# Gathers at another place in the period, another order for the first group, and fewer DMAs for the values

## The chip, the cores and the metric

One core of one Trainium2 chip runs the kernel. The metric is the device time of one execution in microseconds (us). Five engines work side by side, each with its own list of instructions in a fixed order: TensorE (PE; its weight loads are shown as PEld), VectorE (DVE), ScalarE (ACT), GpSimd (POOL) and SyncE (SP), which here only issues DMAs. They wait for each other with semaphores.

## What is computed

A decoder layer over 32 sequences of 64 tokens, 512 wide: attention with a cache, attention over a context, and a small gated feed-forward part, each followed by a normalisation. The change lies in the first attention:

```python
k_sel = k_cache[block_idx].reshape(-1, NKV, HD)     # 16 blocks of 32 positions, 8 groups, 128 wide
v_sel = v_cache[block_idx].reshape(-1, NKV, HD)
k_full = jnp.concatenate([k_sel, k[0]], axis=0)     # 512 cached and 64 new positions
v_full = jnp.concatenate([v_sel, v[0]], axis=0)
scores = jnp.einsum('bhld,bhtd->bhlt', qh, k_full) / math.sqrt(HD)
attn = jax.nn.softmax(scores, axis=-1)
out = jnp.einsum('bhlt,bhtd->bhld', attn, v_full)   # 32 heads; 4 heads share a group
```

The reference also turns queries and new keys by one rotation (all tokens stand at one position); the kernel turns the cached keys back instead (`rotate`). The tile `rkv` holds the gathered keys and, when they are turned, the gathered values.

## The kernel before

All products are made in three terms, with each operand split in a high part (ACT copies it to a shorter type) and a low part (POOL or DVE subtracts). The first attention runs in 64 periods k = 0 to 63; k = 4 g + c belongs to sequence of groups g (0 to 15, two halves of the tokens with 8 groups each), and c counts 0 to 3. Periods -2 and -1 only prepare. In each engine's program the loop over k writes the order out by hand; a loop step k does values and projection of k, part of the scores and softmax of k + 1, and the queries and first scores of k + 2.

PE (L1808): `values(k)` first (L1781: 18 blocks of keys, 3 terms, 4 quarters of 32 rows; 216 small matmuls with 216 weight loads), then scores, queries and projections with 288 or 512 columns, and one small task per period for the next group: new keys at c = 0, transposed cached keys at c = 1, new values at c = 2. `values(k)` waits for POOL's `low(8k+7)`, and for the values' loads `in_va` and `in_vb` when a group begins.

POOL (L738): the low parts of the softmax (`low`, L726), of the weights (L484) and of the outputs (`out_low`, L731). Ahead of the step's splits it issues, for groups 1 to 7, the gathers of cached keys at c = 0 and of cached values at c = 1 (four indirect DMAs each, L701, from 512-byte rows), and at c = 2 `values_low` (L717).

SP (L603): weights come through three slots of `raw`, each load waiting for the split of the third load before it. For a new group SP stores the split values to memory (`keep_values`, L567: 4 DMAs for the high and 4 for the low part), stores keys and new values (`keep_new`), and loads values into a ring `vh`, `vl` of 22 blocks, copied to all four 32-row quarters, since each quarter works on its own queries: 4 early blocks (`early_values`, at c = 2) and 14 late ones (`late_values`, at c = 3, when the last `values` of the old group is done). A load of blocks is 4 DMAs of 32 rows for each part (L543). Groups 8 to 15 load what groups 0 to 7 stored. ACT stores the softmax's row sums (`kept_r`, L909) and loads them back spread over 128 rows (L917).

For the first group, the order on SP is: indices, five tiles of x and wq, the rotation's constants, more weights; then at k = -1 `keep_values(0)`, x for the sums (`load_x`, 2 MB), `keep_new(0)`, and, when these stores have landed, the loads of the values.

Of the kernel before, what the change touches and what calls it, by code (L numbers as in the profile page):

```python
# [17 lines left out]
G = 8  # L18
# [138 lines left out]

def out_bank(k, t):
    return 3 if k == GROUPS - 1 and t == 3 else O_BANK[f"w{t}"]
# [29 lines left out]
def task(k):  # L189

    if k == -2:
        return []
    if k == -1:
        return [("vn", 0)]
    g, c = divmod(k, 4)
    return [({0: "kn", 1: "kT", 2: "vn"}[c], g + 1)] if g < G - 1 and c < 3 else []
# [53 lines left out]
def decoder_kernel(nc, xt, x, ctxt, fcos, fsin, wq_v, wk_v, wv_v, wo_v, k_cache, v_cache, block_idx,  # L250
                   wq2_v, bqk_in, wkv2_v, wo2_v, xbo, fw_v, fb, fa_v, fB, fp, out):
    with ExitStack() as top:
# [7 lines left out]
        def pair(name, shape, scope=top):  # L260
# [6 lines left out]
        bi = block_idx.rearrange("(k a) -> a k", a=4)  # L267
# [24 lines left out]
        in_kt, in_va, in_vb, out_kv, out_v, out_x, out_r, in_r = (  # L292
            sig(n, 16) for n in ("in_kt", "in_va", "in_vb", "out_kv", "out_v", "out_x", "out_r", "in_r"))
# [18 lines left out]
        of_sp = (in_idx, in_cst, in_kt, in_va, in_vb, out_kv, out_v, out_x, in_bqk, *in_x, *in_raw, *in_first)  # L312
# [13 lines left out]
        with ExitStack() as one:  # L326
# [11 lines left out]
            cosb = sb("cosb", [128, 64], F32, one)  # L338
            sinb = sb("sinb", [128, 64], F32, one)
            ccol = sb("ccol", [128, 2], F32, one)  # L340
# [126 lines left out]
        def low_on_dve(kind, n):  # L467
            return (kind == "wo2" and n % 2 == 1) or (kind == "x" and n % 2 == 0) or (kind, n) == ("wq", 0)
# [41 lines left out]
        def sync_program(sp):  # L510
# [24 lines left out]
            def load_values(n, b0, b1, sem, event):  # L535

                b = b0
                while b < b1:
                    s = (KB * n + b) % VSLOTS
                    m = min(b1 - b, VSLOTS - s)  # L540
                    for dst, src in ((vh, kept_v[0]), (vl, kept_v[1])):
                        for a in range(4):
                            sp.dma_start(f(dst[32 * a:32 * a + 32, s:s + m, :]),  # L543
                                         src[n % G][:, b:b + m, :]).then_inc(sem(event), 16)
# [12 lines left out]
            def load_keys(n):  # L557
                gate.wait_ge(s_done, 32 * (n - 1))
                for dst, src in ((kTh, kept_k[0]), (kTl, kept_k[1])):
                    sp.dma_start(f(dst[:, n % 2, :]), src[n % G]).then_inc(in_kt(n), 16)  # L560

            def keep_values(g):
                gate.wait_ge(kv_hi, ("v", 1, g))
                gate.wait_ge(pool_low, ("v", g))
                for dst, src in ((kept_v[0], krot), (kept_v[1], rkv)):
                    for a in range(4):
                        sp.dma_start(dst[g][:, a:16:4, :], src[32 * a:32 * a + 32, :, :]).then_inc(out_v(("v", g)), 16)  # L567

            def keep_new(g):
                gate.wait_ge(tile_lo, ("kT", g))  # L570
                gate.wait_ge(tile_lo, ("kn", g))
                for dst, src in ((kept_k[0], kTh), (kept_k[1], kTl)):
                    sp.dma_start(dst[g], f(src[:, g % 2, :])).then_inc(out_kv(("k", g)), 16)
                gate.wait_ge(tile_lo, ("vn", g))
                for dst, src in ((kept_v[0], vnh), (kept_v[1], vnl)):
                    for a in range(2):
                        sp.dma_start(dst[g][:, 16 + a, :], f(src[32 * a:32 * a + 32, :])).then_inc(out_kv(g), 16)
                gate.wait_ge(out_v, ("v", g))
                gate.wait_ge(out_kv, g)

            for a in range(4):
                sp.dma_start(bidx[32 * a:32 * a + 32, :], bi[a:a + 1, :].to_broadcast([32, 4]),
                             allow_slow_non_contiguous=True).then_inc(in_idx("blocks"), 16)
            for a in FIRST[:5]:
                load(*a)
            sp.dma_start(cosb[:, :], fcos.to_broadcast([128, 64])).then_inc(in_cst("cos"), 16)
            sp.dma_start(sinb[:, :], fsin.to_broadcast([128, 64])).then_inc(in_cst("sin"), 16)
            for i, v in enumerate((fcos, fsin)):
                sp.dma_start(
                    ccol[:, i:i + 1], v.rearrange("a (d o) -> (a d) o", o=1).unsqueeze(1).to_broadcast([64, 2, 1]),  # L590
                    allow_slow_non_contiguous=True).then_inc(in_cst("all"), 16)
            for a in FIRST[5:10]:
                load(*a)
            at = 0
# [3 lines left out]
            for i in (10, 11):  # L598
                wait_split(gate, *FIRST[i - 10])
                load(*FIRST[i])  # L600
            sp.dma_start(bqk[:, :], bqk_in).then_inc(in_bqk("bqk"), 16)

            for k in range(-1, GROUPS):  # L603
# [5 lines left out]
                while at < min(end_of_next, first_of_next + 3):  # L609
                    load_one(at)  # L610
                    at += 1
                fresh = 0 if k == -1 else g + 1 if c == 2 and 0 <= g < G - 1 else None
                if fresh is not None:
                    keep_values(fresh)
                if k == -1:
                    for a in FIRST:
                        wait_split(gate, *a)
                    for p in range(2):
                        load_x(p, 0)
                while at < end_of_next:  # L620
# [64 lines left out]
        def gpsimd_program(pool):  # L685
# [1474 lines left out]
```

## Time and profile before

| | us |
|---|---|
| median of 3 runs (lowest, highest) | 3016.27 (3014.52, 3018.03) |
| the profiled execution | 3017.59 |
| its span, first to last instruction | 3015.8 |
| PE busy | 2859.4 (95%) |
| PE weight loads busy | 2566.4 (85%) |
| DVE, ACT, POOL busy | 1836.0, 1503.5, 1487.3 |
| PE on the chain that ended last | 57% of the span |
| mean granted clock of PE | 0.976 |

The first attention takes the span up to about 1790 us, and the change touches that part alone. A busy PE is not a PE at full clock: the granted clock is read beside it, by stretch. In the views below, "idle before" or a name in brackets after an arrow tells what ended an engine's wait; "issue" means that nothing the profile shows was waited for.

### The profile page before, as it was taken

The page shows a single profiled execution, that of the slowest core. Times are in us where ns is not written, and L with a number is a line of the kernel's source. Part 1 is how long each engine was busy: PE and PEld are TensorE (multiplying, and loading weights), DVE is VectorE, ACT ScalarE, POOL GpSimd, SP SyncE. Part 2 cuts the span into 40 slices and gives each one's busy share as a digit, 9 for nine tenths or more (in the row PEclk, how much of TensorE's full clock was granted, in tenths as well). Part 3 has the DMA queues.
Part 4 walks back from the last instruction along what each step waited for, and adds up shares of the span by engine and source line. Part 5 has one row for each costly group of instructions (what it writes and reads, how often), then busy time and mean ns, then how long its engine had stood idle before and what let it go on. Part 6 is the DMA issues. An engine that isn't in the chain of part 4 may idle for free.

```text
span 3015.8 us, 68202 instructions
## 1 busy us (share of the span) xinstructions
PE 2859.4 (95%) x28800; PEld 2566.4 (85%) x28800; DVE 1836.0 (61%) x3289; ACT 1503.5 (50%) x3202; POOL 1487.3 (49%) x1261
## 2 busy tenths in 40 slices
PE   4899999999999999999999989999999999999997
PEld 3788788788788888888888879999999999999986
DVE  4566556566566666666666665655555556555566
ACT  4455555555466555665565544543334444333344
POOL 5566666666667666666666662121213312121124
PEclk8899999999999999999999999999999999999999
DMA  4233132232232423122222222111112111111101
GB/s 145 59 84 87 60 91 73 70 91 67 75 102 74 142 78 84 52 83 77 83 60 75 72 86 63 32 46 32 46 32 57 53 32 41 37 46 32 29 18 56
DMA packets 108874, 197.98 MB, mean 66 GB/s; under 512 B 25112, under 2 KB 35608, under 8 KB 108568
## 3 DMA queue, kind: packets, MB, share of 16 engines
q1 hardware_dynamic: 88856, 154.81, 18.1%
q10 hardware_dynamic: 17664, 34.61, 3.5%
q8 instruction: 227, 3.72, 0.5%
q0 software_dynamic: 2048, 4.20, 0.5%
q14 instruction: 79, 0.65, 0.1%
HBM read 176.78 MB, written 16.78 MB: 64 GB/s over the span
## 4 chain that ended last, share of the span: by engine, by line
PE 57%; DVE 24%; ACT 7%; issue 7%; POOL 2%; DMA 1%; ACTq 1%; SPq 1%; DVEq 0%; POOLq 0%
PE big L1689 25%; PE bank L1689 13%; PE bank L1781 12%; DVE nmx L1303 7%; DVE P L1309 5%; PE big L1781 5%; DVE xacc L1331 3%; DVE rall L1325 3%; DVE qTl L1298 2%; ACT qTh L844 2%; PE big L1761 2%; ACT P L889 2%; ACT oTh L904 1%; ACT pth L898 1%; ACTq L909 1%
## 5 line engine op out<-in xcount | busy, mean ns | idle before, releaser
L726 POOL TENSOR_TENSOR ptl<-P,pth 128x576 fp32r<-128x576 f32 x512 | 723.7, 1432 | 228.5 <-ACT pth L898 227.8
L889 ACT ACTIVATE P<-big,nmx 128x576 f32<-128x576 f32 x512 | 378.8, 740 | 324.0 <-DVE nmx L1303 319.3
L1781 PE MATMUL bank<-pth,vh 32*128 32x256 f32 x2304 | 382.8, 299 | 63.1 <-issue 32.7
L1309 DVE STREAM_TRANSPOSE P<-P 128x576 f32<-128x576 f32 x512 | 386.3, 764 | 72.5 <-ACT P L889 72.5
L1781 PE MATMUL bank<-pth,vl 32*128 32x256 f32 x2304 | 377.8, 295 | 4.2 <-issue 4.2
L1303 DVE TENSOR_REDUCE nmx<-big 128x1 f32<-128x576 f32 x512 | 376.6, 746 | 4.4 <-PE big L1761 2.9
L1781 PE MATMUL bank<-ptl,vh 32*128 32x256 f32 x2304 | 376.0, 294 | 3.2 <-issue 3.2
L898 ACT ACTIVATE pth<-P 128x576 fp32r<-128x576 f32 x512 | 347.2, 681 | 48.5 <-DVE P L1309 47.4
L1781 PE MATMUL big<-pth,vh 32*128 32x256 f32 x2304 | 364.0, 301 | 4.8 <-issue 4.4
L1781 PE MATMUL big<-pth,vl 32*128 32x256 f32 x2304 | 357.3, 294 | 5.7 <-issue 5.7
L1781 PE MATMUL big<-ptl,vh 32*128 32x256 f32 x2304 | 356.4, 294 | 2.1 <-issue 2.1
L1781 PEld LDWEIGHTS bank<-pth,vh 32*128 32x128 f32 x2304 | 269.4, 201 | 78.5 <-issue 75.1
L731 POOL TENSOR_TENSOR oTl<-rall,oTh 128x256 fp32r<-128x256 f32 x256 | 183.4, 738 | 247.6 <-ACT oTh L904 247.6
L1325 DVE TENSOR_TENSOR rall<-bank,rall 128x256 f32<-128x256 f32 x128 | 48.3, 419 | 411.5 <-PE big L1781 411.5
L804 POOL TENSOR_TENSOR P<-P,sm 128x512 f32<-128x512 f32 x64 | 66.8, 1045 | 456.1 <-DVE sm L1524 456.1
L904 ACT ACTIVATE oTh<-rall 128x256 fp32r<-128x256 f32 x256 | 93.6, 412 | 396.4 <-DVE rall L1325 396.4
L1689 PE MATMUL big<-yTh,wqTl 128*128 128x256 f32 x1008 | 285.4, 283 | 0.0
L1689 PE MATMUL big<-yTl,wqTh 128*128 128x256 f32 x1008 | 285.3, 283 | 0.0
L1689 PE MATMUL big<-yTh,wqTh 128*128 128x256 f32 x1008 | 285.1, 283 | 0.0
L1781 PEld LDWEIGHTS bank<-ptl,vh 32*128 32x128 f32 x2304 | 269.4, 201 | 5.7 <-issue 5.7
L1781 PEld LDWEIGHTS bank<-pth,vl 32*128 32x128 f32 x2304 | 269.1, 201 | 5.6 <-issue 5.6
L1781 PEld LDWEIGHTS big<-pth,vh 32*128 32x128 f32 x2304 | 249.0, 201 | 11.4 <-issue 11.4
(282 smaller groups left out, 9183.6 us busy)
## 6 DMA issues: line engine op xcount, KB each, us to landing
rall<-kept_r ACTq DMA_DIRECT2D x64, 512.0 KB
raw<-in_wo SPq DMA_DIRECT2D x64, 256.0 KB, 2.8
raw<-in_wq SPq DMA_DIRECT2D x62, 256.0 KB, 2.8
raw<-in_xWq SPq DMA_DIRECT2D x33, 256.0 KB, 2.8
raw<-in_xWo SPq DMA_DIRECT2D x32, 256.0 KB, 2.8
rawb<-in_xWo SPq DMA_DIRECT2D x32, 256.0 KB, 2.7
rawb<-in_xWq SPq DMA_DIRECT2D x31, 256.0 KB, 2.7
vh<-kept_vh SPq DMA_DIRECT2D x28, 224.0 KB, 4.0
```

What stands on the lines that cost most here:

```text
L726: pool.tensor_tensor(third_columns(ptl, i), blocks_of(i), f(third_columns(pth, i)), ALU.subtract).then_inc(p_low(i), 1)
L731: pool.tensor_tensor(out_quarter(ol[:, :, :], a), rall_quarter(a), f(out_quarter(oh[:, :, :], a)), ALU.subtract).then_inc(o_low((k, a)), 1)
L804: pool.tensor_tensor(pv, pv, sm2[:, :].unsqueeze(2).to_broadcast([128, 8, 64]), ALU.mult).then_inc(p_norm((2, n)), 1)
L889: act.activation(P[:, i % PSLOTS, :].rearrange("p (k n) -> p k n", k=2), ps_s[i % 2][:, :, 0:HALF], ACT.Exp, bias=nmx[:, i % 8:i % 8 + 1], ...
L898: act.activation(third_columns(pth, i), blocks_of(i), ACT.Copy).then_inc(p_hi(i), 1)
L904: act.activation(out_quarter(oh[:, :, :], a), rall_quarter(a), ACT.Copy).then_inc(o_hi((k, a)), 1)
L1303: dve.tensor_reduce(nmx[:, i % 8:i % 8 + 1], ps_s[i % 2][:, :, 0:HALF], AX.XY, ALU.max, negate=True).then_inc(max_done(i), 1)
L1309: dve.transpose(P[:, i % PSLOTS, :], P[:, i % PSLOTS, :]).then_inc(p_turned(i), 1)
L1325: dve.tensor_tensor(rall_quarter(a), ps_o[a][:, 0:256].rearrange("p (u t j) -> p u t j", u=2, t=4), rall_quarter(a), ALU.mult).then_inc(o_ ...
L1331: dve.tensor_tensor(xa(4 * part(k) + t), ps_o[out_bank(k, t)], xa(4 * part(k) + t), ALU.add).then_inc(acc_done((k, t)), 1)
L1689: t = pe.matmul(dst, a, b, start=first and i == 0, stop=final and end)
L1781: m = pe.matmul(ps_o[a][:, 0:256], v[r, s, :], p[r, lo:hi + 1:hi - lo, b, :, :], start=first, stop=final)
```

## The change

Five things are changed together. (1) POOL issues `gather_k` of a group at the end of the step k = 4 g - 1 and not at the start of k = 4 g, and `gather_v` at the end of its step, each between `low(8(k+1)+7)` and `low(8(k+2))`. (2) `values_low` and `values_hi` of groups 1 to 7 move back within c = 2; for group 0 they move forward, as does the new values' task. (3) Values are stored with one DMA for each part and loaded with one DMA for each part and piece, with another order of the 16 cached blocks in memory (`block_of`); the new values likewise; their semaphore is separate from the keys'. (4) For the first group, SP stores and loads the values ahead of x, the keys' store comes last, and x7 and wv0 come ahead of the first three `raw` loads. (5) The rotation's constants and the indices are laid out outside, so that each comes with one DMA; the low parts of x0 to x7 are all made on DVE. The diff, cut:

```diff
+def block_of(b):
+    return 4 * (b % 4) + b // 4 if b < 16 else b
...
     if k == -2:
+        return [("vn", 0)]
+    if k == -1:
         return []
-    if k == -1:
-        return [("vn", 0)]
...
-            return (kind == "wo2" and n % 2 == 1) or (kind == "x" and n % 2 == 0) or (kind, n) == ("wq", 0)
+            return (kind == "wo2" and n % 2 == 1) or (kind == "x" and (n < HT or n % 2 == 0)) or (kind, n) == ("wq", 0)
...
                     for dst, src in ((vh, kept_v[0]), (vl, kept_v[1])):
-                        for a in range(4):
-                            sp.dma_start(f(dst[32 * a:32 * a + 32, s:s + m, :]),
-                                         src[n % G][:, b:b + m, :]).then_inc(sem(event), 16)
+                        sp.dma_start(f(dst[:, s:s + m, :]), src[n % G][:, b:b + m, :].unsqueeze(0).to_broadcast(
+                            [4, 32, m, 128])).then_inc(sem(event), 16)
...
             def load_keys(n):
                 gate.wait_ge(s_done, 32 * (n - 1))
+                gate.wait_ge(out_kv, n % G)
...
                 for dst, src in ((kept_v[0], krot), (kept_v[1], rkv)):
-                    for a in range(4):
-                        sp.dma_start(dst[g][:, a:16:4, :], src[32 * a:32 * a + 32, :, :]).then_inc(out_v(("v", g)), 16)
-
-            def keep_new(g):
+                    sp.dma_start(dst[g][:, 0:16, :].rearrange("i (a j) d -> a i (j d)", a=4),
+                                 src[:, :, :].rearrange("p j d -> p (j d)")).then_inc(out_v(("v", g)), 16)
+
+            def keep_new_values(g):
+                gate.wait_ge(tile_lo, ("vn", g))
+                for dst, src in ((kept_v[0], vnh), (kept_v[1], vnl)):
+                    sp.dma_start(dst[g][:, 16:18, :].rearrange("i a d -> a i d"), f(src[:, :])).then_inc(out_n(g), 16)
+                gate.wait_ge(out_v, ("v", g))
+                gate.wait_ge(out_n, g)
+
+            def keep_keys(g):
                 gate.wait_ge(tile_lo, ("kT", g))
                 gate.wait_ge(tile_lo, ("kn", g))
                 for dst, src in ((kept_k[0], kTh), (kept_k[1], kTl)):
-                    sp.dma_start(dst[g], f(src[:, g % 2, :])).then_inc(out_kv(("k", g)), 16)
-                gate.wait_ge(tile_lo, ("vn", g))
-                for dst, src in ((kept_v[0], vnh), (kept_v[1], vnl)):
-                    for a in range(2):
-                        sp.dma_start(dst[g][:, 16 + a, :], f(src[32 * a:32 * a + 32, :])).then_inc(out_kv(g), 16)
-                gate.wait_ge(out_v, ("v", g))
-                gate.wait_ge(out_kv, g)
-
-            for a in range(4):
-                sp.dma_start(bidx[32 * a:32 * a + 32, :], bi[a:a + 1, :].to_broadcast([32, 4]),
-                             allow_slow_non_contiguous=True).then_inc(in_idx("blocks"), 16)
+                    sp.dma_start(dst[g], f(src[:, g % 2, :])).then_inc(out_kv(g), 16)
+
+            sp.dma_start(bidx[:, :], block_idx).then_inc(in_idx("blocks"), 16)
             for a in FIRST[:5]:
                 load(*a)
-            sp.dma_start(cosb[:, :], fcos.to_broadcast([128, 64])).then_inc(in_cst("cos"), 16)
-            sp.dma_start(sinb[:, :], fsin.to_broadcast([128, 64])).then_inc(in_cst("sin"), 16)
-            for i, v in enumerate((fcos, fsin)):
-                sp.dma_start(
-                    ccol[:, i:i + 1], v.rearrange("a (d o) -> (a d) o", o=1).unsqueeze(1).to_broadcast([64, 2, 1]),
-                    allow_slow_non_contiguous=True).then_inc(in_cst("all"), 16)
+            sp.dma_start(turns[:, :], rope).then_inc(in_cst("all"), 16)
             for a in FIRST[5:10]:
                 load(*a)
+            for i in (10, 11):
+                wait_split(gate, *FIRST[i - 10])
+                load(*FIRST[i])
             at = 0
             while at < 3:
                 load_one(at)
                 at += 1
-            for i in (10, 11):
-                wait_split(gate, *FIRST[i - 10])
-                load(*FIRST[i])
...
-                while at < min(end_of_next, first_of_next + 3):
+                fresh = g + 1 if c == 2 and 0 <= g < G - 1 else None
+                if k == -1:
+                    keep_values(0)
+                    gate.wait_ge(out_v, ("v", 0))
+                    load_values(0, 0, 16, in_va, 0)
+                while at < min(end_of_next, first_of_next + (2 if k == -1 else 3)):
                     load_one(at)
                     at += 1
-                fresh = 0 if k == -1 else g + 1 if c == 2 and 0 <= g < G - 1 else None
-                if fresh is not None:
-                    keep_values(fresh)
                 if k == -1:
+                    keep_new_values(0)
+                    load_values(0, 16, 18, in_vb, 0)
                     for a in FIRST:
                         wait_split(gate, *a)
                     for p in range(2):
                         load_x(p, 0)
+                    keep_keys(0)
+                if fresh is not None:
+                    keep_values(fresh)
                 while at < end_of_next:
                     load_one(at)
                     at += 1
                 if fresh is not None:
-                    keep_new(fresh)
-                if k == -1:
-                    early_values(0)
-                    late_values(0)
-                elif c == 2 and g < 15:
+                    keep_new_values(fresh)
+                if c == 2 and 0 <= g < 15:
                     early_values(g + 1)
+                if fresh is not None:
+                    keep_keys(fresh)
...
@@ gpsimd_program
                 early, late_ones = PLAN[k]
-                if 0 <= g < G - 1 and c == 0:
-                    gather_k(g + 1)
-                if 0 <= g < G - 1 and c == 1:
-                    gather_v(g + 1)
+                if k == -1:
+                    values_low(0)
                 for a in early:
                     weight_low(*a)
-                if k == -1 or (0 <= g < G - 1 and c == 2):
-                    values_low(g + 1)
...
                     low(8 * (k + 1) + 5)
+                if 0 <= g < G - 1 and c == 2:
+                    values_low(g + 1)
...
                     low(8 * (k + 1) + 7)
+                if k == 4 * (g + 1) - 1 and -1 <= g < G - 2:
+                    gather_k(g + 2)
+                if 0 <= g < G - 1 and c == 1:
+                    gather_v(g + 1)
                 if real(k + 2):
                     low(8 * (k + 2))
...
@@ scalar_program
-                if k == -1 or (0 <= g < G - 1 and c == 2):
-                    values_hi(g + 1)
...
+                if 0 <= g < G - 1 and c == 2:
+                    values_hi(g + 1)
                 if after:
                     exponent(8 * (k + 1) + 6)
...
+                if k == -2:
+                    values_hi(0)
                 if after:
                     spread_sums(k + 1)
...
@@ tensor_program, values
-                            m = pe.matmul(ps_o[a][:, 0:256], v[r, s, :], p[r, lo:hi + 1:hi - lo, b, :, :], start=first,
+                            m = pe.matmul(ps_o[a][:, 0:256], v[r, s, :], p[r, lo:hi + 1:hi - lo, block_of(b), :, :], start=first,
```

`turns` is one tile that holds cosines, sines and a column pair; `rope` and `block_idx` are laid out to 128 rows before the launch.

## Rows read from the trace of the kernel before

**Rows 1.** Waits of PE over the span: us in total, times, longest us.

```profile
PE bank L1781 <- issue: 40.1, 39, 26.2
PE bank L1689 <- POOL xTl L484: 16.8, 1, 16.8
```

**Rows 2.** Periods: stretch, us, busy PE PEld DVE ACT POOL (instructions), PEclk, DMA share, GB/s.

```profile
193.33:228.01 34.68, 30.39 (x324) 26.33 (x325) 20.06 (x36) 15.62 (x35) 21.64 (x19) 0.90 0.16 47
774.25:808.61 34.36, 30.19 (x326) 26.31 (x326) 20.05 (x36) 15.62 (x35) 21.63 (x19) 0.90 0.16 48
228.01:259.35 31.34, 29.42 (x318) 25.41 (x318) 17.09 (x30) 15.84 (x35) 21.65 (x19) 0.89 0.17 52
808.61:839.39 30.78, 28.21 (x318) 24.59 (x318) 17.11 (x30) 15.85 (x35) 21.69 (x19) 0.94 0.18 53
1023.66:1048.37 24.71, 24.41 (x312) 21.86 (x313) 16.54 (x29) 14.84 (x33) 16.69 (x14) 1.00 0.15 44
1172.63:1197.33 24.70, 24.41 (x312) 21.86 (x313) 16.53 (x29) 14.83 (x33) 16.68 (x14) 1.00 0.57 154
```

**Rows 3.** Values stages by windows: k = 3, 4, 5, and inside k = 4.

```profile
168.64:175.20 6.56, 6.56 (x216) 6.53 (x216) 2.11 (x3) 2.52 (x5) 5.46 (x4) 1.00 0.54 162
193.33:206.50 13.17, 11.16 (x217) 9.82 (x217) 1.95 (x3) 2.54 (x5) 9.23 (x8) 0.74 0.28 82
228.01:240.80 12.79, 11.31 (x217) 9.71 (x217) 1.92 (x3) 2.58 (x5) 9.24 (x8) 0.73 0.27 84
196.00:200.60 4.60, 2.60 (x32) 1.39 (x27) 0.00 (x0) 0.21 (x1) 3.79 (x4) 0.85 0.17 56
200.60:206.10 5.50, 5.50 (x104) 5.50 (x108) 0.00 (x0) 0.00 (x0) 3.05 (x3) 0.50 0.21 51
```

**Rows 4.** Timeline of POOL around a gather and in a plain period: start, us, what.

```profile
176.38 1.43 POOL L731 TENSOR_TENSOR oTl<-rall,oTh 128x256 fp32r<-128x256 f32 x2 [2.28 <-ACT oTh L904]
...
188.10 2.83 POOL L726 TENSOR_TENSOR ptl<-P,pth 128x576 fp32r<-128x576 f32 x2 [0.78 <-ACT pth L898]
...
194.92 0.96 POOL L701 DMA_INDIRECT rkv<-in_k_cache,idx  x1
...
198.68 0.95 POOL L701 DMA_INDIRECT rkv<-in_k_cache,idx  x1 [0.30 <-issue]
```

**Rows 5.** SP's late load of k = 39 in the timeline, and two windows of loads.

```profile
1179.41 1.70 SPq L543 DMA_DIRECT2D vh<-kept_vh  x4
...
1180.50:1188.50 8.00, 8.00 (x44) 6.81 (x44) 5.97 (x11) 5.40 (x14) 5.56 (x6) 1.00 1.00 228
7.60:10.00 2.40, 0.00 (x0) 0.00 (x0) 1.80 (x12) 1.32 (x3) 0.75 (x1) 1.00 1.05 405
```

**Rows 6.** ACT's DMA queue, `kept_r` store, then `rall` load, a window each: packets, MB.

```profile
q10 hardware_dynamic: 132, 0.02, 3.6%
...
q10 hardware_dynamic: 144, 0.52, 37.1%
```

**Rows 7.** The first group in the timeline, and the window that follows it.

```profile
14.16 2.48 POOL L484 TENSOR_TENSOR xTl<-xacc,xTh 128x512 fp32r<-128x512 f32 x2
...
40.10 1.30 POOL L717 TENSOR_TENSOR rkv<-rkv,krot 128x512 f32<-128x512 f32 x1
...
53.82 0.96 SPq L532 DMA_DIRECT2D xacc<-in_x  x2
...
66.77 1.69 SPq L543 DMA_DIRECT2D vh<-kept_vh  x4
...
80.92 0.58 PE L1781 MATMUL bank<-pth,vh 32*128 32x256 f32 x2 [26.17 <-issue]
...
80.90:86.60 5.70, 5.68 (x104) 5.70 (x108) 0.00 (x0) 0.00 (x0) 0.00 (x0) 0.50 0.01 3
```

**Rows 8.** The first period of the second half, k = 32: SP's timeline, PE's wait.

```profile
983.85 1.99 SPq L543 DMA_DIRECT2D vh<-kept_vh  x4
...
PE bank L1781 <- DMA vl<-kept_vl: 3.7, 1, 3.7
```

More of the change, by code:

```diff
@@ L247, in split3, with decoder_kernel @@
     return [(ah, bh), (ah, bl), (al, bh)]
-def decoder_kernel(nc, xt, x, ctxt, fcos, fsin, wq_v, wk_v, wv_v, wo_v, k_cache, v_cache, block_idx,
+def decoder_kernel(nc, xt, x, ctxt, rope, wq_v, wk_v, wv_v, wo_v, k_cache, v_cache, block_idx,
                    wq2_v, bqk_in, wkv2_v, wo2_v, xbo, fw_v, fb, fa_v, fB, fp, out):
@@ L266, in decoder_kernel @@
         vc_v = v_cache.rearrange("n b h d -> (n b h) d")
-        bi = block_idx.rearrange("(k a) -> a k", a=4)
         kept_v = [nc.dram_tensor(f"kept_v{s}", (G, 32, KB, 128), F32, kind="Internal").ap() for s in "hl"]
@@ L291, in decoder_kernel @@
         in_raw = [sig(f"in_raw{i}", 16) for i in range(6)]
-        in_kt, in_va, in_vb, out_kv, out_v, out_x, out_r, in_r = (
-            sig(n, 16) for n in ("in_kt", "in_va", "in_vb", "out_kv", "out_v", "out_x", "out_r", "in_r"))
+        in_kt, in_va, in_vb, out_kv, out_v, out_n, out_x, out_r, in_r = (
+            sig(n, 16) for n in ("in_kt", "in_va", "in_vb", "out_kv", "out_v", "out_n", "out_x", "out_r", "in_r"))
         in_x2, in_bqk, in_bob, in_pcol, in_fbb, out_done = (
@@ L311, in decoder_kernel @@
         of_act_dma = (out_r, in_r)
-        of_sp = (in_idx, in_cst, in_kt, in_va, in_vb, out_kv, out_v, out_x, in_bqk, *in_x, *in_raw, *in_first)
+        of_sp = (in_idx, in_cst, in_kt, in_va, in_vb, out_kv, out_v, out_n, out_x, in_bqk, *in_x, *in_raw, *in_first)
         ident = sb("ident", [128, 128])
@@ L337, in decoder_kernel @@
             rall = sb("rall", [128, 8, 128], F32, one)
-            cosb = sb("cosb", [128, 64], F32, one)
-            sinb = sb("sinb", [128, 64], F32, one)
-            ccol = sb("ccol", [128, 2], F32, one)
+            turns = sb("turns", [128, 130], F32, one)
+            cosb, sinb, ccol = turns[:, 0:64], turns[:, 64:128], turns[:, 128:130]
             cs2 = sb("cs2", [128, 1], F32, one)
@@ L864, in new_value_hi @@
                 if g >= 1:
-                    gate.wait_ge(out_kv, g - 1)
+                    gate.wait_ge(out_n, g - 1)
                 act.activation(vnh[:, :], ps_o[2][0:64, 0:128], ACT.Copy).then_inc(tile_hi(("vn", g)), 1)
@@ L1244, in rotation_scales @@
                 gate.wait_ge(in_cst, "all")
-                dve.tensor_scalar(cosb[:, :], cosb[:, :], SCALE, None, ALU.mult).then_inc(prep("cos"), 1)
-                dve.tensor_scalar(sinb[:, :], sinb[:, :], SCALE, None, ALU.mult).then_inc(prep("sin"), 1)
-                dve.tensor_tensor(ccol[:, :], ccol[:, :], ccol[:, :], ALU.mult).then_inc(prep("squares"), 1)
+                dve.tensor_scalar(cosb, cosb, SCALE, None, ALU.mult).then_inc(prep("cos"), 1)
+                dve.tensor_scalar(sinb, sinb, SCALE, None, ALU.mult).then_inc(prep("sin"), 1)
+                dve.tensor_tensor(ccol, ccol, ccol, ALU.mult).then_inc(prep("squares"), 1)
                 gate.wait_ge(prep, "squares")
@@ L1259, in rotate @@
                 dst = krot[:, :, :].rearrange("p b (d o) -> p b d o", o=2)
-                cb = cosb[:, :].unsqueeze(1).to_broadcast([128, 4, 64])
-                sn = sinb[:, :].unsqueeze(1).to_broadcast([128, 4, 64])
+                cb = cosb.unsqueeze(1).to_broadcast([128, 4, 64])
+                sn = sinb.unsqueeze(1).to_broadcast([128, 4, 64])
                 for o in range(2):
@@ L2135, in _lay_out @@
     fa = a['L0_ffn_A'].transpose(1, 0, 2).reshape(4, 128, 128).transpose(1, 0, 2).reshape(128, 512)
-    laid = [('xt', _blocks(x)), ('x', a['x']), ('ctxt', _blocks(c)), ('cos', a['L0_attn_freqs_cos']),
-            ('sin', a['L0_attn_freqs_sin']), ('wq', _blocks(a['L0_attn_wq'])), ('wk', _blocks(a['L0_attn_wk'])),
+    cos, sin = (np.broadcast_to(a[f'L0_attn_freqs_{w}'], (128, 64)) for w in ('cos', 'sin'))
+    ccol = np.stack([np.repeat(a[f'L0_attn_freqs_{w}'][0], 2) for w in ('cos', 'sin')], axis=1)
+    blocks = np.repeat(a['L0_attn_block_idx'].reshape(4, 4).T, 32, axis=0)
+    laid = [('xt', _blocks(x)), ('x', a['x']), ('ctxt', _blocks(c)), ('rope', np.concatenate([cos, sin, ccol], axis=1)), ('wq', _blocks(a['L0_attn_wq'])), ('wk', _blocks(a['L0_attn_wk'])),
             ('wv', _blocks(a['L0_attn_wv'])),
             ('wo', a['L0_attn_wo'].reshape(512, 32, 128).transpose(1, 2, 0)), ('k_cache', a['L0_attn_k_cache']),
-            ('v_cache', a['L0_attn_v_cache']), ('block_idx', a['L0_attn_block_idx']),
+            ('v_cache', a['L0_attn_v_cache']), ('block_idx', blocks),
             ('xWq', _blocks(a['L0_xattn_Wq'].T)), ('bias', bias), ('xWkv', _blocks(a['L0_xattn_Wkv'].T)),
```

## The prediction

> **What bounds the kernel now.** I read the waits of TensorE (PE) first [rows 1]. Idle PE time is small, and two single waits stand out: 26.2 us ahead of the first values stage (L1781) and 16.8 us ahead of the first query. Then I cut the span into periods, from one values stage to the next [rows 2]. A plain period takes 24.71 us; the six periods k = 4, 8, ..., 24 take 34.7 to 34.4 us (first and last shown), the seven k = 1, 5, ..., 25 some 31.3 (k = 5 and 25 shown). These are the ones that begin with a gather on POOL. The reader is to see that "PE busy" hides this: busy time is up as well, because the granted clock is 0.90 and 0.89 of 2.4 GHz there.
>
> The values stages alone [rows 3] say where it goes: 6.56 us plain, 13.17 and 12.79 with a gather beside it. From 196.0 to 200.6 only 32 matmuls start (7.0 per us, against 216 in 6.56 us, 33 per us, plain), and after that the clock stands at 0.50, 1.2 GHz, until the stage is done. POOL's four gathers run from 194.92 to 199.63 [rows 4], so PE is starved from 1.3 us after the first one's start to 0.9 us after the last one's end. Nothing that PE waits for is late; I take the coincidence in all 13 stages as the cause. So each gather that lies on a values stage costs 6.2 to 6.6 us.
>
> **Gathers moved.** The gather of keys goes behind the last split that values(k+1) needs. In the trace that split ends 1.4 us after 188.10, at 189.5, and values(4) begins at 193.33 [rows 2, 4]: 3.8 us of lead. Four gathers take 4.7 us; the starved stretch would run from 190.8 to 195.1, and 1.8 us of it fall on the values stage. What is starved ahead of it is 512-column matmuls, which need few instructions; I count nothing, and 0.5 us as the other end. Loss: 1.8 us x (1 - 7.0/33) = 1.4 us where it was 6.6. The POOL splits behind the gather come 2 us later than in a plain period, and POOL then still waits 2.28 us for ACT ahead of `out_low` [rows 4], which hides it. Gathers of values: the same geometry, 1.5 us instead of 6.6 of the period's length (31.34 - 24.71). Gain: 7 x 5.1 = 36 us, and 6 x 6.6 = 40 us for the keys, if something else delays those values stages anyway (below); else 6 x 5.2 = 31. From both sides: all of 13 x 6.6 = 86, or nothing, if the cost goes with the gather. A stall of 1.4 us may also bring the half clock; that adds at most 2.9 us to a stage: 5.70 us ran at 0.50 in [rows 7].
>
> `values_low`, `values_hi` in c = 2 move from one gap of their engines into another (POOL 1.3 us, ACT 0.6 us): nothing. `block_of` changes an address only. The wait of `load_keys` is for a store periods ago.
>
> **Stores and loads of values.** On SP's queue the 8 issues of a late load (16 where the ring wraps) take some 1.7 us for each 4 [rows 5]; 2 (4) replace them. PE does not wait for issues here, so that is worth nothing by itself. What counts is how the new DMAs run. The new form has a side with 4 as its slowest dimension ([4, 32, m, 128] with a repeat of 4, or [4, 32, 512]). One DMA of before has that form too, the store of `kept_r`: it shows 132 packets for 128 rows, where the load of `rall`, 128 on both sides, shows 144 [rows 6]. I read the packets beyond 128 as one report per DMA engine that took part: 4 and 16. So I expect the new value DMAs on 4 of the 16 engines. The Trainium skill, page "DMA: Bandwidth & Descriptors", section "Why a DMA increments its semaphore by 16 and not by 1", says so: the number of engines is the largest up to 16 that divides the slowest dimension of both sides. By that rule the time is my forecast; without it, the third rival; of a load of this form no run here shows anything yet.
>
> The price of four engines comes from two windows [rows 5]: loads over 128 partitions moved 405 GB/s on 16 engines, 25 GB/s each; the value loads of before, 32 partitions at a time, 228 GB/s, 14.25 each. A late load is 14 blocks x 128 rows x 512 B x 2 = 1.835 MB, 459 KB per engine: 18.3 us or 32.2 us (8.0 before). I take 18.3: the new load writes 128 partitions. It may start when values(4g+3) is done. At the plain boundary SP issues at 1179.41, 6.8 us into the period that began at 1172.63 [rows 2, 5]; with 0.9 us until data flow and 0.5 until the semaphore is seen, it is done 26.5 us into a period of 24.7. New wait of PE: 1.85 us, at the 7 boundaries ahead of k = 36, ..., 60. For the 7 boundaries k = 4, ..., 28 the store, the early load and the keys lie ahead on the same engines; one us more each, 2.85. At k = 32 SP comes late already (983.85, PE waits 3.7 us [rows 8]): 1 MB of x and 18.3 us behind that make some 8 us more. Sum: 13 + 20 + 8 = 41 us lost. The raw weights queued behind the late load land with it; ACT's next `wo` split waits as long as PE does, not longer.
>
> **First group.** PE's 16.8 us ends when POOL, behind the gather of keys, has split x1 and x3 (14.16, 2.48 us) [rows 1, 7]. These go to DVE (some 0.7 us each), and eight small DMAs ahead of and between the first tiles become two: I count the first query 8 us earlier, and `values_low(0)`, which ended at 41.4, at about 33.4. Then the values' store no longer stands behind x (2 MB, issued 53.82) and the loads no longer wait until 66.77 [rows 7]. On four engines: 33.4, store 5.2 + 2.5 for issue and receipt, load of 16 blocks (2.1 MB, 21 us) + 2.5, new values behind it 3.5, the last two blocks 4.3: 72.4, against 80.92. PE, which was ready 26.2 us before 80.92, is ready some 5 us earlier, at about 50, and still waits 22 us. Gain 8 us. What hid the gather of the next keys there, that stall, still stands.
>
> **Sum.** -36 - 40 + 41 - 8 = -43 us on the profiled 3017.6 (span 3015.8). The median of the runs is 1.3 below the profiled one: 2973 us. With stalls from 0 to 4 us per boundary, 2945 to 3005.
>
 A late load then takes 32.2 us, PE waits 15.7 us at each boundary: 7 x 15.7 + 7 x 20.2 + 22 = 273 us; after each such wait the values stage runs at 1.2 GHz, 15 x 2.85 = 43 us [rows 7]; the first group ends 12 later instead of 8 earlier. -76 + 273 + 43 + 12 = +252: 3268 us. It decides from about 21.6 GB/s per engine down: there 15 stalls of 4.7 us eat the 84 us gained. The Trainium skill, page "SBUF — State Buffer", section "Door 1: The DMA port swizzle", has a rule that speaks for it: partition p and p + 32 share a port, so blocks 0 and 1, and 2 and 3, would meet row by row. By that rule alone this rival would be the forecast; the rows bear out that few partitions are slow, not that these pairs meet.
> 2. Gathers starve PE wherever they are issued, and only change place. For: the cause is not seen in any wait. Against: what lies under them now issues a seventh to a third of the instructions per us. Gain of 76 gone: 3049 us.
> 3. The DMAs use all 16 engines. Then no boundary stalls (8 us in a slack of 17), the first loads land by 52: -36 - 31 - 29 = -96: 2920 us. Against it stands [rows 6].
>
> **Chances.** Forecast 0.42, rival 1 0.28 (with lesser collisions in it, 3080 to 3280), rival 2 0.12, rival 3 0.18. Range 2905 to 3200: it takes in rival 3, the forecast, rival 2 and half of rival 1. Faster by over 0.2% (6 us, about what a measurement of this kernel can tell from no change): 0.42 + 0.18, less 0.03 for tails, 0.57; within 0.05; slower 0.38.
>
> **What would show it.** Right: values stages of c = 0 and c = 1 at 7 to 8 us and the clock at 1.00 through them; PE's longest wait at k = 0 some 22 us, on `vl`; a wait of 1 to 4 us for `vl` at every fourth period; a value load that shows 256 rows and 8 reports at about 100 GB/s. Wrong: 53 GB/s there and waits of 15 us (rival 1); stages of 13 us (rival 2); 230 GB/s or more (rival 3). My weakest step is the rate of four engines, then the half clock.

## The result: 3.3% slower

The changed kernel takes 3117.01 us (median; lowest 3113.13, highest 3126.03) against 3017.8 us before: ratio 1.0334, 95% interval 1.0320 to 1.0348. The forecast was 2973 us, with a range of 2905 to 3200 and 0.38 on slower. The profiled execution has a span of 3121.8 us, 106 us more than before.

The page of the changed kernel, engines over the span:

```profile
span 3121.8 us, 67899 instructions
PE 2830.7 (91%) x28800; PEld 2552.9 (82%) x28800; DVE 1834.4 (59%) x3293; ACT 1504.9 (48%) x3202; POOL 1483.1 (48%) x1257
```

Its longest waits of PE (us in total, times, longest us), which answer to [rows 1]:

```profile
PE bank L1788 <- DMA vl<-kept_vl: 160.7, 15, 21.4
PE bank L1788 <- issue: 39.2, 15, 34.2
```

PE is busy for 29 us less than before and yet ends later. The 15 waits for `vl` are the 15 boundaries between groups, 10.7 us each in the mean; before there was one such wait, of 3.7 us [rows 8]. The 34.2 us stand ahead of the first values stage (26.2 in [rows 1]).

Periods of the changed kernel, columns as in [rows 2]: k = 4, 5, 25, 33, 36, 39.

```profile
199.85:229.98 30.13, 27.85 (x324) 25.01 (x325) 18.88 (x34) 15.68 (x35) 16.48 (x14) 0.93 0.14 47
229.98:255.24 25.26, 24.85 (x316) 22.26 (x317) 17.08 (x30) 15.84 (x35) 19.41 (x18) 1.00 0.19 59
...
810.35:835.60 25.25, 24.81 (x316) 22.27 (x317) 17.09 (x30) 15.79 (x34) 19.41 (x18) 1.00 0.20 59
1049.06:1073.77 24.71, 24.38 (x312) 21.86 (x313) 16.54 (x29) 14.85 (x33) 16.73 (x14) 1.00 0.14 45
1131.63:1158.24 26.61, 26.29 (x313) 23.76 (x313) 15.40 (x27) 14.92 (x33) 15.35 (x14) 0.92 0.11 30
1208.39:1245.17 36.78, 24.38 (x312) 21.87 (x313) 17.69 (x30) 14.78 (x32) 18.12 (x15) 0.86 0.37 101
```

Against [rows 2]: the gather periods have shrunk, 34.68 to 30.13 (k = 4) and 31.34 to 25.26 (k = 5). The last period of a group has grown: k = 39 was 24.70 and is 36.78, with the same PE work (24.41 and 24.38 us busy). And the period behind a boundary, k = 36 for one, takes 26.61 instead of 24.71.

One boundary in the timeline (start, us, engine, line, what; in brackets the wait): SP's late load in k = 39 and PE's first values of k = 40.

```profile
1215.17 0.50 SPq L545 DMA_DIRECT2D vh<-kept_vh  x1
1215.72 0.51 SPq L545 DMA_DIRECT2D vl<-kept_vl  x1
...
1217.74 8.97 SPq L563 DMA_DIRECT2D kTl<-kept_kl  x1
...
1245.17 0.58 PE L1788 MATMUL bank<-pth,vh 32*128 32x256 f32 x2 [12.40 <-DMA vl<-kept_vl]
```

The first microsecond of that stage as a window, columns as in [rows 2]:

```profile
1245.17:1246.17 1.00, 1.00 (x17) 1.00 (x21) 0.00 (x0) 0.61 (x2) 0.00 (x0) 0.50 0.47 131
```

SP issues 6.8 us into the period, as foreseen, and now in 1.06 us. From the issue to PE 30.0 us go by, where the forecast had 0.9 + 18.3 + 0.5 = 19.7. The stage then begins at a granted clock of 0.50, 1.2 GHz.

The first group on SP, which answers to [rows 7]:

```profile
34.74 0.67 SPq L569 DMA_DIRECT2D kept_vh<-krot  x1
...
43.50 0.54 SPq L545 DMA_DIRECT2D vh<-kept_vh  x1
...
46.24 18.16 SPq L575 DMA_DIRECT2D kept_vl<-vnl  x1
77.00 0.56 SPq L545 DMA_DIRECT2D vh<-kept_vh  x1
```

The values' store is issued at 34.74, where they were ready only at 41.40 before [rows 7], but the load of 16 blocks, issued at 43.50, lasts until 75.96, and what comes behind it is late: the issue of one small store lasts 18.16 us, the last two blocks follow at 77.00, and the first values start at 83.44 (80.92 before).

### The profile page after: what moved, and what is told of

It is laid out like the page before. It is cut to its first block, busy times and chain, and to the rows that moved or that the text cites. A ratio compares the mean times of both kernels' runs of the same rounds, so it can differ in the third digit from the quotient of the medians.

```text
span 3121.8 us, 67899 instructions
## 1 busy us (share of the span) xinstructions
PE 2830.7 (91%) x28800; PEld 2552.9 (82%) x28800; DVE 1834.4 (59%) x3293; ACT 1504.9 (48%) x3202; POOL 1483.1 (48%) x1257
## 4 chain that ended last, share of the span: by engine, by line
PE 58%; DVE 15%; DMA 15%; ACT 5%; issue 5%; POOL 2%; SPq 1%; ACTq 1%; DVEq 0%; POOLq 0%
PE big L1696 25%; PE bank L1696 14%; DMA vl<-kept_vl 13%; PE bank L1788 12%; DVE nmx L1310 4%; PE big L1768 3%; DVE P L1316 3%; PE big L1788 3%; DVE xacc L1338 2%; DVE rall L1332 2%; DVE qTl L1305 1%; ACT qTh L849 1%; DMA raw<-in_wo 1%; ACT P L894 1%; PE bank L1689 1%
## 5 line engine op out<-in xcount | busy, mean ns | idle before, releaser
L1788 PE MATMUL big<-pth,vh 32*128 32x256 f32 x2304 | 352.5, 299 | 0.7 <-issue 0.7
L1788 PE MATMUL big<-pth,vl 32*128 32x256 f32 x2304 | 344.6, 292 | 1.4 <-issue 1.4
L1788 PE MATMUL big<-ptl,vh 32*128 32x256 f32 x2304 | 343.0, 290 | 0.0
L1768 PE MATMUL big<-kTh,qTh 128*128 128x288 f32 x1024 | 232.5, 309 | 22.4 <-ACT P L894 20.6
```

Source lines behind the costliest of these rows:

```text
L1768: m = pe.matmul(ps_s[i % 2][:, h, 0:HALF], l, r[:, HALF * h:HALF * h + HALF], start=j == 0, stop=j == 2)
L1788: m = pe.matmul(ps_o[a][:, 0:256], v[r, s, :], p[r, lo:hi + 1:hi - lo, block_of(b), :, :], start=first, stop=final)
```

## The experiments

The theory after the result: the merged loads do run on four DMA engines, as forecast, but at well under 25 GB/s each. First I took the change apart.

**Loads split again, all else as changed** (`split_loads`).

```diff
-                        sp.dma_start(f(dst[:, s:s + m, :]), src[n % G][:, b:b + m, :].unsqueeze(0).to_broadcast(
-                            [4, 32, m, 128])).then_inc(sem(event), 16)
+                        for a in range(4):
+                            sp.dma_start(f(dst[32 * a:32 * a + 32, s:s + m, :]),
+                                         src[n % G][:, b:b + m, :]).then_inc(sem(event), 16)
```

> The changed kernel with one thing undone: values are loaded again with four DMAs of 32 rows for each part and piece; stores, orders and gathers stay as changed. Theory (the merged load sits on four DMA engines and its rate is what PE waits for at the 15 boundaries and ahead of the first values): the waits of PE for vl go from 160.7 us in 15 to under 8 us in 1 or 2, the values stages behind them run at full clock again (some 28 us in all), and the first values start near 60 us instead of 83.4. From 3117 that takes 67.6 + 17.7 + 67.3 us (the periods before the boundaries), 28 us and 24 us: 2913 us, 2900 to 2930. Rival (the merged stores, the new order on SP or the later gathers make the values late): most of the waits stay, above 3080 us.

Measured: 2940.09 us, ratio to before 0.9744 (0.9728 to 0.9760). That single edit is worth 177 us. One wait of PE for `vl` is left, of 3.0 us. Between the two traces the period c = 3 of all groups gives 153.1 us, c = 0 behind it 19.6 (the half clock), the start 16.75 (first values at 66.69). It came out 27 us above 2913: the first values were 7 us later than I wrote, and the half clock costs 19.6, not 28, which makes 15 of the 27. Most of the rest is that I added up traces: the two profiled executions lie 185.6 us apart, the medians 176.9. The rival, above 3080, is out.

**Gathers alone, in the kernel before** (`gathers_only`; the values' splits of c = 2 move back with them).

```diff
-                if 0 <= g < G - 1 and c == 0:
-                    gather_k(g + 1)
-                if 0 <= g < G - 1 and c == 1:
-                    gather_v(g + 1)
...
                     low(8 * (k + 1) + 6)
                     low(8 * (k + 1) + 7)
+                if k == 4 * (g + 1) - 1 and -1 <= g < G - 2:
+                    gather_k(g + 2)
+                if 0 <= g < G - 1 and c == 1:
+                    gather_v(g + 1)
...
```

> The kernel before with the gathers of groups 1 to 7 issued late in a period and their low and high parts of values moved back within c = 2; DMAs and first group as before. Theory (a gather starves PE only beside a values stage, whose small matmuls need many instructions): periods k = 4, 8, ..., 24 fall from 34.6 to some 28.3 us, k = 5, ..., 25 from 31.4 to 25.3: 6 x 6.3 + 42 - 3 us, 2940 us, 2930 to 2955. Rival (the gather starves PE wherever it is issued): 3010 to 3025 us.

Measured: 2951.47 us, ratio 0.9774 (0.9757 to 0.9790). In its timeline, POOL's last gather ahead of k = 4:

```profile
188.98 0.94 POOL L701 DMA_INDIRECT rkv<-in_k_cache,idx  x1 [0.30 <-issue]
```

Windows of the same trace, columns as in [rows 2]: values stage k = 4, inside it the starved microsecond, the periods k = 4 and 5.

```profile
188.87:195.50 6.63, 6.18 (x196) 6.10 (x200) 1.92 (x3) 2.54 (x5) 6.51 (x6) 1.00 0.34 109
...
190.00:191.00 1.00, 0.55 (x16) 0.47 (x14) 0.79 (x2) 0.77 (x3) 1.00 (x1) 1.00 0.77 299
...
188.87:217.87 29.00, 26.27 (x325) 23.34 (x325) 20.04 (x36) 15.61 (x35) 20.20 (x17) 1.00 0.18 52
217.87:243.16 25.29, 24.86 (x316) 22.27 (x317) 17.12 (x30) 15.86 (x35) 19.46 (x18) 1.00 0.19 59
```

The last gather runs to 189.92, 1.1 us into the stage, and PE loses 0.45 us in the microsecond after it; 196 matmuls start in these 6.63 us, where [rows 3] had a stretch of 4.6 us with 32, and the clock stays at 1.00. So a gather costs PE only where it meets the small matmuls of a values stage. That rival of mine is out.

**Merged loads alone, in the kernel before** (`merged_only`: the first diff, the other way round).

> The kernel before with only the loads of values merged into one DMA for each part and piece; stores, gathers and the first group's order as before. Theory (four engines): the late load takes 23 to 28 us instead of 8, PE waits 8 to 14 us at each of 15 boundaries and 20 us more ahead of the first values, and the values stages of the second half start at the half clock: 3150 to 3240 us. Rival (the loads are slow only in company with the merged stores or the later gathers): 3020 to 3060 us.

Measured: 3155.29 us, ratio 1.0446 (1.0426 to 1.0467). The first values start at 94.71, and among the waits of PE stands:

```profile
PE bank L1780 <- DMA vl<-kept_vl: 146.2, 15, 18.0
```

The loads are slow by themselves. Here they cost 138 us, in the changed kernel 177: the wait at a boundary hides the gather of keys, which POOL still issues ahead of it (before k = 4 from 206.79 to 211.51, and the values stage begins at 216.87). The six periods k = 4, 8, ..., 24 are shorter by 25.7 us together than before (k = 4: 30.00 and 34.68), as the prediction had it for gathers that meet a late values stage.

Next, why four engines are slower than 25 GB/s each.

**Loads cut in pairs of quarters** (`pair_loads`).

```diff
+                        cuts = (0, 64, 128) if dst is vh else (0, 32, 96, 128)
+                        for r0, r1 in zip(cuts, cuts[1:]):
+                            sp.dma_start(f(dst[r0:r1, s:s + m, :]), src[n % G][:, b:b + m, :].unsqueeze(
+                                0).to_broadcast([(r1 - r0) // 32, 32, m, 128])).then_inc(sem(event), 16)
```

> The changed kernel, with the loads cut otherwise: the high part in two DMAs, partitions 0 to 63 and 64 to 127; the low part in three, partitions 0 to 31, 32 to 95 and 96 to 127. A DMA over two quarters is copied from the same 32 rows by two engines, by the reading so far. Theory (two quarters of one half, p and p + 32, meet in writing; p + 32 and p + 64 do not): packets of the high part take well over 400 ns in the mean, those of partitions 32 to 95 of the low part 270 to 310 ns. Rival (engines that read the same rows of memory at one time are slow): both alike, well over 400 ns. Third (the long packets come from other transfers on the same engines): both alike, 280 to 350 ns while no other load runs. The whole: 3050 to 3250 us, since fewer engines carry each load.

Measured: 3317.58 us, above what I gave. DMA queue 1 in the late load of k = 43 (packets, MB, their time as a share of 16 engines), 12 to 16 us into the period, in the first pair:

```profile
q1 hardware_dynamic: 17, 0.12, 12.6%
```

And 32 to 34 us into it, where the second pair of the high part ends:

```profile
q1 hardware_dynamic: 16, 0.11, 12.8%
```

A share of 12.5% is two of 16 engines: a DMA over two quarters runs on two, and all of these DMAs on the same two. In the first window 0.126 x 16 x 4 us / 17 = 474 ns a packet; in the second 0.128 x 16 x 2 us / 15 packets of 7168 B = 273 ns. In neither does another transfer of note run, so the third explanation, other transfers, doesn't explain the 474. The second window still belongs to a pair p, p + 32: a pair can start with long packets and come out of them, so these two windows don't tell the first two explanations apart. The last pair on the queue, p + 32 and p + 64 of the low part, does. In its window 40 to 44 us into the period:

```profile
q1 hardware_dynamic: 21, 0.15, 9.1%
```

That is 0.091 x 16 x 4 us / 21 = 277 ns a packet. In the six late loads that the ring leaves in one piece (k = 3, 19, 23, 39, 43, 47) I followed one engine's packets through the trace in the order of the queue: the 32 of this pair last about 274 to 313 ns in the mean, those of the first pair of the high part 333 to 488, of the second 305 to 348. All three read common rows, so common rows by themselves are out. The theory's "well over 400" held for the first pair in three loads only (419, 435, 488).

**Four engines that write other partitions, or read rows of their own.** Two edits, each alone and both together. With stretches of 24 rows the four engines write p, p + 24, p + 48, p + 72 at one time (`lanes_24`; `lanes_24_alone` without its second DMA from the third group on; three quarters then hold values of other keys, so only the times count):

```diff
+                        sp.dma_start(f(dst[0:96, s:s + m, :]), src[n % G][0:24, b:b + m, :].unsqueeze(0).to_broadcast(
+                            [4, 24, m, 128])).then_inc(sem(event), 16)
+                        sp.dma_start(f(dst[96:128, s:s + m, :]), src[n % G][:, b:b + m, :]).then_inc(sem(event), 16)
```

With copies in memory each engine has its own source (`own_rows`, whose stores, not shown, write four copies; `lanes_24_own` has both edits):

```diff
-        kept_v = [nc.dram_tensor(f"kept_v{s}", (G, 32, KB, 128), F32, kind="Internal").ap() for s in "hl"]
+        kept_v = [nc.dram_tensor(f"kept_v{s}", (4, G, 32, KB, 128), F32, kind="Internal").ap() for s in "hl"]
...
+                        sp.dma_start(f(dst[:, s:s + m, :]), src[:, n % G, :, b:b + m, :]).then_inc(sem(event), 16)
```

> The changed kernel with its loads cut otherwise: partitions 0 to 95 come with one DMA of four stretches of 24 rows (rows 0 to 23 of memory for each), partitions 96 to 127 with a plain one of 32 rows; so three quarters hold values of other keys than the reference's. Still four engines, still the same rows of memory read by all four at one time, but the four partitions written at one time are now p, p + 24, p + 48, p + 72. Theory (the long packets come from two engines writing p and p + 32): at the boundaries k = 39, 43, 47 the mean packet falls from 397 to 452 ns to 272 to 300 ns, and the load lasts 15 to 17 us instead of 28 to 30, the wait of PE falls under 2 us there; the whole 2950 to 3000 us. Rival (the common rows of memory, or other transfers): packets stay at 380 ns or more, the load lasts over 20 us, the wait is 5 us or more; 3010 to 3070 us.

> The changed kernel with four copies of the stored values in memory: each of the four engines of a load reads a copy of its own; the stores are 4 x 6 DMAs for each part, all else stays. The partitions written at one time are p, p + 32, p + 64, p + 96 as before. Theory (p and p + 32 meet in writing): at k = 39, 43, 47, where nothing is stored any more, packets stay at 380 to 460 ns in the mean and PE waits 11 to 15 us. Rival (engines that read the same rows at one time are slow): 272 to 300 ns there, the load lasts 18 us, PE waits under 3 us. The whole: 3080 to 3200 us by the theory, as the stores take more of SP's time and of the DMA engines in the first half.

> The run with stretches of 24 rows again, but without the plain DMA for partitions 96 to 127 from the third group on (those partitions keep old values, and three quarters have values of other keys), so that nothing runs beside the four engines in the first microseconds of a load. The boundaries k = 39, 43, 47, the first 2 us of data, in which no other transfer runs: 543 ns a packet in the changed kernel, 390 to 499 with own copies. Theory (only the partitions written at one time matter): 272 to 290 ns from the first microsecond on, as the four engines here write to p, p + 24, p + 48, p + 72. Rival (reading the same rows at one time costs as much by itself): 400 ns or more there. A late load, 48 packets on each engine: 14 to 17 us by the theory, 20 us or more by the rival; no waits of PE for vl over 1 us by the theory.

> Both at once: stretches of 24 rows, each from a copy of its own, and no DMA for partitions 96 to 127 from the third group on (old values there). The same boundaries and the same first 2 us. By the theory (writing alone) it is like the run with 24 rows from common rows, 272 to 290 ns; if common rows cost something by themselves, this run is faster than that one by it: 272 to 290 against 330 ns or more. The first half is slower by the 48 stores of a group, so the whole, 3020 to 3130 us, tells nothing.

They took 3011.65 (`lanes_24`), 3246.41 (`own_rows`), 2973.13 (`lanes_24_alone`) and 3115.37 us (`lanes_24_own`), one timed execution each. The cleanest place to compare is 20 to 24 us into k = 43, where little but the values' load is left on queue 1 (packets, MB, share of 16 engines). The changed kernel:

```profile
q1 hardware_dynamic: 36, 0.25, 26.3%
```

Four engines, each with rows of its own (`own_rows`):

```profile
q1 hardware_dynamic: 52, 0.34, 24.3%
```

Stretches of 24 rows, common rows (`lanes_24_alone`):

```profile
q1 hardware_dynamic: 59, 0.42, 24.9%
```

Both (`lanes_24_own`):

```profile
q1 hardware_dynamic: 56, 0.40, 24.0%
```

All shares are near 25%: four engines, busy throughout. What differs is what they get done: 34, 47, 58 and 56 of these packets carry 7168 B, and they last 487, 331, 274 and 275 ns in the mean (for the third, 0.249 x 16 x 4 us / 58). So it is the partitions written at one time that make packets long, and 24-row stretches go at 26 GB/s an engine. That it is p and p + 32 that meet, and not p + 32 and p + 64, rests on the pairs above. Common rows cost nothing by themselves (274 against 275), but where the partitions meet they add to it (487 against 331). That they keep the engines in step is my reading, not shown.

Several of these expectations missed. For `lanes_24` at k = 39, 43, 47 the packets of a load lasted 385 to 404 ns in the mean, as the rival had it, the loads 18.6 to 19.9 us and the waits 2.8 to 4.1 us, between theory and rival, and the whole is the rival's; but 20 to 24 us into k = 43, where nothing else passes on queue 1, a packet took 276 ns. For `own_rows` PE waited 7.5 to 8.9 us, between the theory's 11 to 15 and the rival's 3, packets took 337 to 373 ns, and the whole came out above 3200. The first 2 us of data (8 to 10 us into the period), which I had named as the test for `lanes_24_alone`, gave 468 to 574 ns, on the rival's side; but `lanes_24_own`, where no rows are common, shows 444 to 513 ns there. So the first packets of a load are long in all these runs, for a reason that stays open, and the test told nothing.

The same runs price the other transfers. In `lanes_24_alone` a load of 48 packets for each engine, 13.1 us at 272 ns, lasted 16.3 to 17.7 us at k = 39, 43, 47: 3 to 5 us more, for the slow first packets and for the weights and keys that pass from 2 to 12 us after its start. The wait there was 0.5 to 1.9 us, where I had said under 1.

**Sixteen engines over 128 partitions** (`wide_rows`): as own copies, with the same stores, but one copy behind the other.

```diff
+                        rows = src[n % G].rearrange("q i b d -> (q i) b d")
+                        sp.dma_start(f(dst[:, s:s + m, :]), rows[:, b:b + m, :]).then_inc(sem(event), 16)
```

> As the run with own copies, but the four copies of a group lie one after the other, so that a load is one DMA with 128 rows on both sides. Theory (the slowest dimension sets the number of engines, and 16 engines over 128 partitions do not meet): packets of 7168 B take 272 to 300 ns, a late load of 1.835 MB lasts 4.5 to 6 us at 300 to 400 GB/s, against 8.4 us and 491 to 503 ns when it is cut in 32-row DMAs; no boundary waits. The whole 2925 to 2960 us; what the extra stores cost decides inside this. Rival (the rate is set by reading memory, not by which partitions are written): 220 GB/s and 490 ns stay.

Measured: 2987.19 us; PE still waits 41.9 us in 7 boundaries of the first half, which I put down to the 48 stores of a group, priced too low: no group is stored in the second half, and no such wait stands there. So the whole missed my 2925 to 2960. The load itself did what was expected (5.2 to 5.3 us). The window 8 to 14 us into k = 43 (last column GB/s), with the loads split:

```profile
1200.07:1206.07 6.00, 6.00 (x34) 5.25 (x34) 3.97 (x7) 3.91 (x9) 4.89 (x6) 1.00 1.01 232
```

With 128 rows on both sides:

```profile
1246.62:1252.62 6.00, 6.00 (x34) 5.25 (x34) 3.97 (x7) 3.91 (x9) 4.89 (x6) 1.00 0.93 377
```

Both keep about 16 engines busy, at 232 and 377 GB/s. So memory can give more than 232 GB/s. That with 16 engines too it is the partitions written at one time that set the rate fits this, but is not shown: the copies in memory changed together with them.

**A version that beats both** (`early_new`): loads and stores split, and for the first group the new values stored first.

```diff
...
                 if k == -1:
+                    send_new_values(0)
                     keep_values(0)
-                    gate.wait_ge(out_v, ("v", 0))
+                    kept_new_values(0)
                     load_values(0, 0, 16, in_va, 0)
+                    load_values(0, 16, 18, in_vb, 0)
```

> The kernel with the loads split in four, which ran at 2940.1 us, with two more edits: the values are stored with four DMAs of 32 rows too, and for the first group the new values are stored first of all (they are ready at 28.9 us, the others at 36.2), so that the loads wait for one receipt instead of two. Theory (the first values wait for the second store, which stood behind 2.1 MB of loads until 61.6 us): the first values start at 54 to 56 us instead of 66.7, PE being ready at 50.6; 2928 us, 2922 to 2933. Rival (something else of the first group is late, and the time comes back as another wait): 2936 to 2943 us.

Measured: 2928.76 us, ratio to before 0.9704 (0.9690 to 0.9717). PE's first values in its timeline:

```profile
56.24 0.58 PE L1793 MATMUL bank<-pth,vh 32*128 32x256 f32 x2 [3.77 <-POOL ptl L734]
```

PE's last wait, 3.77 us, now ends with POOL's split, no longer with a transfer. The split stores and the new order were not run apart.

## Why the prediction was wrong, step by step

The forecast was some 43 us faster, and the kernel is 99 us slower. The time lies inside my range only because the range took in half of rival 1: it falls into that rival's stretch for lesser collisions, 3080 to 3280.

**Right: where the time was lost before, and the gathers.** The -76 us supposed that late values stages hide the rest of the keys' gathers; without such waits the prediction's own terms are -36 - 31 = -67, and measured alone it is -66 (3017.3 to 2951.5). The values stages run at full clock, and only the tail of a gather touches them. The periods c = 1 became shorter by 5.3 us in the mean of seven (forecast 5.1), c = 0 by 5.5 in the mean of six (5.2; k = 4 went from 34.68 to 29.00). The seven periods c = 2 in which the values' splits moved became longer by 3 us together, where I had put that at nothing.

**Right: four engines.** The share of 25% shows it directly. The Trainium skill, page "DMA: Bandwidth & Descriptors", section "Why a DMA increments its semaphore by 16 and not by 1", gave the number, the largest up to 16 that divides the slowest dimension of both sides; the trace agrees for 4 and for the 2 of the pairs. Rival 3 is out.

**Wrong: "I take 18.3: the new load writes 128 partitions".** This is the step that failed, and it sets the sign. An undisturbed engine does run at my rate: 64 packets of 272 ns are 17.4 us. But 128 partitions don't matter when the four that are written at one time are p, p + 32, p + 64 and p + 96. At k = 39, 43, 47 the load took 28.0, 30.5 and 27.7 us: 17.4, plus, as an estimate from `lanes_24_alone`, about 4 for the first packets and for the weights and keys on the same engines; the 6 to 9 that are left I put down to the meeting of partitions. The Trainium skill, page "SBUF — State Buffer", section "Door 1: The DMA port swizzle", has p and p + 32 on one port; I gave that rule to rival 1 and said the rows did not bear it out. The runs do: 487 ns against 274. Rival 1 was right in its mechanism and in the sign, but 14.25 GB/s for each engine was too low. The loads that the ring leaves in one piece ran at 60 to 81 GB/s in all, 15 to 20 each; their packets get short towards the end (272 to 295 ns), by my reading as the engines come out of step. Its decision point, 21.6 GB/s, held.

**Wrong: nothing, or 1 us in the first half, for what shares the engines.** I let the weights "land with" the load. Weights and keys run on other engines than the four as well (12 to 16 us into k = 43 queue 1 is at 69% of 16 engines), but also on these. With the slow first packets they cost 3 to 5 us for each load (`lanes_24_alone`), and in the first half the load's data began 10.4 to 10.8 us into the period (k = 3, 19, 23), not 7.7, behind the early values and the keys: +41 was forecast for the 15 boundaries. The difference from the run with split loads is 153 us in the periods ahead of the boundaries, and 20 of the half clock behind them, which I had counted in rival 1 only (1.3 us a stage; my bound was 2.9).

**Wrong: the first group, -8.** Stored at 34.74, about as foreseen (33.4), but the load of 16 blocks took 31 us, not 21, and the new values' store stood behind it, so that the last two blocks came at 77.00. +2.5 us. With split loads the first values start 14 us earlier than before (80.92 to 66.69), and with split stores and the new values stored first 25 (56.24).

**Sum.** By the medians: gathers -66, first group and all else but the loads -11 (2951.5 to 2940.1), loads +177, 17 of it in the first group: +100. Two parts gain, and the form of one DMA takes back more than twice as much. These shares hold in this order only: put into the kernel before, the merged loads cost 138, since they hide gathers. The merged stores were not priced by themselves.

## What to carry to other kernels

A DMA that looks better as one instruction can be worse as a transfer: look which dimension is outermost on each side, and which partitions are written at the same moment, before the issues on the queue are counted. Price a transfer from a row of its own shape, and add what else runs on the same engines while it lasts; where no row has that shape and the sign hangs on it, the chances should say so. And keep engines that only look idle, like POOL with its gathers, away from stages that issue many small instructions.

## What the runs showed of the hardware that I had not expected

Four DMA engines that write partitions p, p + 32, p + 64, p + 96 at one time take 487 ns for a packet of 7168 B, and 331 if each reads its own rows, where four on p, p + 24, p + 48, p + 72 take 274. While the four engines were behind, single issues on SP lasted 8.97 and 18.16 us; with split loads the first of these, the keys' load in k = 39, took 0.43. All DMAs over two quarters ran on the same two engines. Why the first packets of a load are long, and why a gather starves PE beside small matmuls, stays open; no run here looked into it.
